# Layer 3 of a four-layer image kernel: its image stage run as two halves of the batch, with another order of steps on each engine

## The edit

The stage takes the batch as two halves of 16 samples (`BH`), named h = 0 and 1; every tile is now 512 columns wide. The inputs are loaded half by half, and the memory that the residual and projected channels use is nine buffers of their own (`ROOM`) instead of mag, fr, ph and fi. Each engine gets a list of steps written out: the spectra of both halves come first in one stretch, then half 0 goes on to its image while DVE and ACT work at half 1's angles, and the projections of half 0 stand between the transforms of half 1. Those first 16 projections share one pair of PSUM banks and wait for the addition before; the last 16 go round over four pairs. The two row transforms of consecutive tiles now share one pair of banks, as do the two spectra. DVE takes over the additions of GpSimd, and no longer waits for the weights ahead of its memset. The stores of half 0's results are issued by SyncE, those of half 1 by ScalarE. The wait helpers, the copies and the arithmetic of each step are as before, on half the columns.

```diff
-TILES = [(s, h) for s in range(SPEC) for h in range(2)]
+TILES = [(s, h) for h in range(2) for s in range(SPEC)]
...
-        tmp = [[sb(f"tmp{n}{i}", [128, NW]) for n in "abcd"] for i in range(2)]
+        tmp = [sb(f"tmp{n}", [128, SPEC, NH]) for n in "abcd"]
...
+        ROOM = 9
+        room = [sb(f"room{i}", [128, L]) for i in range(ROOM)]
+        res = [t[0:C, :] for t in room]
+        ys = [t[C:C + C3, :] for t in room]
...
-            for n in [2, 3, 4, 5, 0, 1]:
-                sp.dma_start(xf[:, n, :], quad(x1d, n)).then_inc(x_in[n], 16)
+            for h in range(2):
+                for n in range(2, 6):
+                    sp.dma_start(xf[:, n, half(h)], quad(x1d, n)[:, half(h)]).then_inc(x_in[n][h], 16)
+            for n in range(2):
+                for h in range(2):
+                    sp.dma_start(xf[:, n, half(h)], quad(x1d, n)[:, half(h)]).then_inc(x_in[n][h], 16)
...
+            def load_x3(b):
+                if b >= ROOM:
+                    sp.wait_ge(o_out[b % ROOM], 16 * (b // ROOM))
+                    sp.sem_inc(waits_passed)
+                sp.dma_start(res[b % ROOM], x3d[b]).then_inc(res_in[b % ROOM], 16)
+            def load_y(b):
+                sp.dma_start(ys[b % ROOM].rearrange("c (h w) -> c h w", w=WW), y24d[:, :, b, :]
+                             ).then_inc(ys_in[b % ROOM], 16)
+            for b in range(ROOM):
+                load_x3(b)
+            sp.wait_ge(y_out[0], 16 * 6)
+            for b in range(ROOM):
+                load_y(b)
+            for b in range(BH):
+                sp.wait_ge(added, b + 1)
+                sp.dma_start(out[b], res[b % ROOM]).then_inc(o_out[b % ROOM], 16)
+                n = b + ROOM - 2
+                if n >= ROOM:
+                    load_x3(n)
+                    if n < BH:
+                        load_y(n)
+            sp.wait_ge(y_out[1], 16 * 6)
+            for n in range(BH, BH + ROOM - 2):
+                load_y(n)
+            for n in range(BH + ROOM - 2, NB):
+                load_x3(n)
...
+            def rows(h, s):
+                i = at(h, s)
+                m = DFT_FRAC if s < FRAC else DFT_FFT
+                if i:
                     pe.wait_ge(rows_turned, 2 * i)
+                pe.wait_ge(x_in[2 + s][h], 16)
+                x = xf[:, 2 + s, half(h)]
+                mm(bank[0][:, 0:NH], [(dft[:, m, :], x)])
+                mm(bank[1][:, 0:NH], [(dft[:, m + 1, :], x)]).then_inc(rows_done, 1)
+            def spectrum(h, s):
+                i = at(h, s)
+                pe.wait_ge(rows_turned, 2 * (i + 1))
+                if i:
+                    pe.wait_ge(spec_copied, 2 * i)
+                complex_product(2, DFT_FRAC if s < FRAC else DFT_FFT,
+                                zt[i % 2][:, 0, :], zt[i % 2][:, 1, :]).then_inc(spec_done, 1)
...
+            def project(b):
+                pe.wait_ge(ys_in[b % ROOM], 16 * (b // ROOM) + 16)
+                pair = 3 if b < BH else b % 4
+                if b < BH:
+                    if b:
+                        pe.wait_ge(added, b)
+                elif b < BH + 3:
+                    pe.wait_ge(icols_turned, 2 * NT)
+                    pe.wait_ge(image_copied, NT)
                     pe.wait_ge(newspec_done, 2 * NT)
+                else:
+                    pe.wait_ge(added, b - 3)
+                for h in range(2):
+                    last = nc.tensor.matmul(bank[2 * pair + h][0:C, :], c2w[C:C + C3, :],
+                                            ys[b % ROOM][:, HALF * h:HALF * (h + 1)], start=True, stop=True)
+                last.then_inc(conv2_done, 1)
...
+            rows(0, 0)
+            rows(0, 1)
+            spectrum(0, 0)
+            rows(0, 2)
+            spectrum(0, 1)
+            rows(0, 3)
+            spectrum(0, 2)
+            rows(1, 0)
+            spectrum(0, 3)
+            rows(1, 1)
+            plain(0)
+            spectrum(1, 0)
+            rows(1, 2)
+            spectrum(1, 1)
+            rows(1, 3)
+            spectrum(1, 2)
+            plain(1)
+            spectrum(1, 3)
+            for s in range(0, 3):
+                new_phase(0, s)
+            low_and_high(0, 0)
+            new_phase(0, 3)
+            low_and_high(0, 1)
+            new_magnitude(0, 0)
+            new_magnitude(0, 1)
+            icols(0, 0)
+            new_magnitude(0, 2)
+            image(0, 0)
+            icols(0, 1)
+            new_magnitude(0, 3)
+            icols(0, 2)
+            image(0, 1)
+            icols(0, 3)
+            image(0, 2)
+            image(0, 3)
+            low_and_high(1, 0)
+            new_phase(1, 0)
+            project(0)
+            low_and_high(1, 1)
+            project(1)
+            new_phase(1, 1)
+            project(2)
+            new_phase(1, 2)
+            new_magnitude(1, 0)
+            project(3)
+            new_phase(1, 3)
+            project(4)
+            icols(1, 0)
+            project(5)
+            new_magnitude(1, 1)
+            project(6)
+            new_magnitude(1, 2)
+            project(7)
+            icols(1, 1)
+            project(8)
+            new_magnitude(1, 3)
+            project(9)
+            image(1, 0)
+            project(10)
+            icols(1, 2)
+            project(11)
+            icols(1, 3)
+            image(1, 1)
+            project(12)
+            image(1, 2)
+            project(13)
+            image(1, 3)
+            for b in range(14, 32):
+                project(b)
...
+            copy_spectrum(0, 0)
+            squares(0, 0)
+            copy_spectrum(0, 1)
+            squares(0, 1)
+            arctan(0, 0)
+            copy_spectrum(0, 2)
+            squares(0, 2)
+            magnitude(0, 0)
+            copy_spectrum(0, 3)
+            squares(0, 3)
...
+            def finish_image(h):
+                act.wait_ge(image_power, FRAC * (h + 1))
+                fn(xf[:, 2:2 + FRAC, half(h)], xf[:, 2:2 + FRAC, half(h)], ACT.Sqrt).then_inc(image_abs, 1)
+                act.wait_ge(image_copied, SPEC * (h + 1))
+                for n in range(2 + FRAC, 6):
+                    act.dma_start(quad(y24d, n)[:, half(h)], xf[:, n, half(h)]).then_inc(y_out[h], 16)
+                act.wait_ge(image_abs, h + 1)
+                for n in range(2, 2 + FRAC):
+                    act.dma_start(quad(y24d, n)[:, half(h)], xf[:, n, half(h)]).then_inc(y_out[h], 16)
...
             link(V.memset(magp[:, :, :, :], 0.0))
+            def turn_rows(h, s):
+                i = at(h, s)
                 dve.wait_ge(rows_done, i + 1)
                 if i >= 2:
                     dve.wait_ge(spec_done, i - 1)
                 for r in range(2):
+                    V.transpose(zt[i % 2][:, r, :], bank[r][:, 0:NH]).then_inc(rows_turned, 1)
...
+            def angle(h, s):
+                ta, tb, tc, td = (t[:, s, :] for t in tmp)
+                dve.wait_ge(squares_done, at(h, s) + 1)
+                V.tensor_tensor(ta, ta, td, ALU.add).then_inc(power_done, 1)
...
+            for s in range(0, 3):
+                turn_rows(0, s)
+            angle(0, 0)
+            turn_rows(0, 3)
+            angle(0, 1)
+            turn_rows(1, 0)
+            angle(0, 2)
+            turn_rows(1, 1)
+            angle(0, 3)
+            turn_rows(1, 2)
+            quadrant(0, 0)
+            turn_rows(1, 3)
+            apply_masks(0)
+            for s in range(1, 4):
+                quadrant(0, s)
+            for s in range(0, 3):
+                wrap(0, s)
+            mix(0, 0)
+            angle(1, 0)
+            wrap(0, 3)
+            mix(0, 1)
+            angle(1, 1)
+            new_spectrum(0, 0)
+            quadrant(1, 0)
+            turn_image(0, 0)
+            new_spectrum(0, 1)
+            angle(1, 2)
+            new_spectrum(0, 2)
+            add_powers(0, 0)
+            turn_image(0, 1)
+            apply_masks(1)
+            turn_image(0, 2)
+            new_spectrum(0, 3)
+            quadrant(1, 1)
+            add_powers(0, 1)
+            turn_image(0, 3)
+            quadrant(1, 2)
+            angle(1, 3)
+            mix(1, 0)
+            quadrant(1, 3)
+            wrap(1, 0)
+            add(0)
+            mix(1, 1)
+            add(1)
+            wrap(1, 1)
+            add(2)
+            new_spectrum(1, 0)
+            add(3)
+            wrap(1, 2)
+            add(4)
+            wrap(1, 3)
+            turn_image(1, 0)
+            add(5)
+            add(6)
+            new_spectrum(1, 1)
+            add(7)
+            new_spectrum(1, 2)
+            turn_image(1, 1)
+            for b in range(8, 11):
+                add(b)
+            new_spectrum(1, 3)
+            turn_image(1, 2)
+            add(11)
+            add_powers(1, 0)
+            turn_image(1, 3)
+            add(12)
+            add_powers(1, 1)
+            for b in range(13, 32):
+                add(b)
```

More of the change, by code:

```diff
@@ L1067, in layer_3 @@
     NH = NW // 2
+    BH = NB // 2
     NT = len(TILES)
```

(269 more changed lines are left out.)

160 lines of the change are left out of this document (39 added, 121 removed).

## What the kernel has to compute

```python
def _forward(x, ...):                                   # L3
    x1 = _c1x1(x, conv1_w)                              # 96 -> 24 channels
    x_0, x_05, x_1 = (x1[:, :C0], x1[:, C0:C1 - C0], x1[:, C1 - C0:C1])   # 8 channels each
    Fre = _frft2d(x_05.astype(C64), angle)              # fractional Fourier transform
    mag, pha = (jnp.abs(Fre), jnp.angle(Fre))
    mag_out = _c1x1(_c3x3(mag * mask1, mag_s_w, mag_s_b) * mask1
                    + _c1x1(mag * mask2, mag_f_w, mag_f_b) * mask2, mag_w, mag_b)
    pha_out = _c1x1(pha, pha_w, pha_b)
    Fre_out = jax.lax.complex(mag_out * jnp.cos(pha_out), mag_out * jnp.sin(pha_out))
    ifrft = jnp.abs(_frft2d(Fre_out, -angle))
    fre = jnp.fft.rfft2(x_1)
    fm, fp = (jnp.abs(fre), jnp.angle(fre))
    mo, po = _c1x1(fm, conv_1_w, conv_1_b), _c1x1(fp, conv_1_w, conv_1_b)
    x_1o = jnp.fft.irfft2(jax.lax.complex(mo * jnp.cos(po), mo * jnp.sin(po)), s=(H, W))
    x_0o = _c1x1(x_0, conv_0_w, conv_0_b)
    return _c1x1(jnp.concatenate([x_0o, ifrft, x_1o], axis=1), conv2_w)   # 24 -> 96, added to x in the kernel
```

## Baseline

| | |
|---|---|
| time, median of 3 runs | 6049.55 us (6035.68 to 6049.97) |
| the profiled execution's own time | 6041.98 us |
| its span in the profile | 6040.1 us |
| mean granted TensorE clock | 0.927 of full speed |
| busy over the span: TensorE (PE) | 5216.1 us (86%) |
| VectorE (DVE) | 5352.6 us (89%) |
| ScalarE (ACT) | 3157.4 us (52%) |
| GpSimd (POOL) | 5419.5 us (90%) |

### Its profile

The page is one execution under the profiler, slowest core; times in us unless marked ns, Lnnn a source line. Parts: engine busy times, 40 slices in busy tenths (PEclk is TensorE's granted clock), DMA queues, the critical chain, the costliest instruction groups (busy, mean ns, idle before and its releaser), DMA issues. The chain is left out here.

```text
span 6040.1 us, 56211 instructions
## 1 busy us (share of the span) xinstructions
PE 5216.1 (86%) x11680; PEld 2146.5 (36%) x11680; DVE 5352.6 (89%) x4799; ACT 3157.4 (52%) x3575; POOL 5419.5 (90%) x2346
## 2 busy tenths in 40 slices
PE   6889988898889988898898888988998888887558
PEld 2333333333333333333333333333333333332123
DVE  4899999999999999999999999999999999998363
ACT  3555555555555555555555555555555555554220
POOL 4999999999999999999999999999999999999000
PEclk8999999999999999999999999999999999998775
DMA  4454444444544444445434444455354444452107
GB/s 112 118 132 107 111 112 124 120 107 107 132 116 101 116 122 119 112 108 126 122 98 122 114 118 118 103 125 126 96 121 113 119 122 105 118 131 59 45 18 191
DMA packets 287196, 677.27 MB, mean 112 GB/s; under 512 B 126261, under 2 KB 126677, under 8 KB 284597
## 3 DMA queue, kind: packets, MB, share of 16 engines
q1 hardware_dynamic: 283316, 662.14, 44.7%
q10 hardware_dynamic: 3584, 12.58, 0.7%
HBM read 575.86 MB, written 48.23 MB: 103 GB/s over the span
## 5 line engine op out<-in xcount | busy, mean ns | idle before, releaser
L733 POOL TENSOR_TENSOR state<-du,bt 128x1024 f32<-128x1024 f32 x1536 | 3594.2, 2364 | 43.4 <-PE ypsum L476 42.3
L476 PE MATMUL ypsum<-state,ident 128*128 128x512 f32 x6144 | 2969.6, 622 | 270.0 <-POOL state L741 168.4
L690 ACT ACTIVATE decay<-delta,aneg 128x1024 f32<-128x1024 f32 x1536 | 1704.3, 1113 | 1388.1 <-DVE state L964 1027.5
L958 DVE TENSOR_TENSOR_SCAN decay<-decay,state 128x1024 f32<-128x1024 f32 x832 | 1901.0, 2285 | 73.9 <-ACT decay L690 50.3
L476 PEld LDWEIGHTS ypsum<-state,ident 128*128 128x128 f32 x6144 | 1193.6, 199 | 1804.0 <-issue 1435.3
L741 POOL TENSOR_TENSOR state<-state,ct 128x1024 f32<-128x1024 f32 x704 | 1662.8, 2362 | 51.9 <-DVE state L958 50.4
L958 DVE TENSOR_TENSOR_SCAN state<-decay,state 128x1024 f32<-128x1024 f32 x704 | 1604.4, 2279 | 24.8 <-ACT decay L690 24.0
L964 DVE TENSOR_TENSOR state<-decay,ct 128x1024 f32<-128x1024 f32 x832 | 1015.3, 1220 | 63.2 <-DMA ct<-bc_d 2.5
L364 PE MATMUL mp<-xpad,r 96*96 96x512 f32 x1152 | 533.5, 596 | 3.0 <-DVE x L923 1.4
L364 PE MATMUL ma<-yn,selj 128*96 128x512 f32 x768 | 340.2, 592 | 3.2 <-ACT yn L631 2.1
L471 PE MATMUL ypsum<-yn,ident 128*128 128x512 f32 x384 | 232.4, 737 | 104.5 <-ACT yn L631 103.0
(11 more groups left out here) (177 smaller groups left out, 3595.7 us busy)
## 6 DMA issues: line engine op xcount, KB each, us to landing
bt<-bc_d SPq DMA_DIRECT2D x2048, 128.0 KB, 2.9
ct<-bc_d SPq DMA_DIRECT2D x2048, 128.0 KB, 4.4
du<-r SPq DMA_DIRECT2D x192, 128.0 KB, 2.4
bc_d<-r SPq DMA_DIRECT2D x64, 256.0 KB, 3.0
xin<-in_x SPq DMA_DIRECT2D x33, 384.0 KB, 3.9
du<-xrev SPq DMA_DIRECT2D x96, 128.0 KB, 2.4
du<-xwrap SPq DMA_DIRECT2D x96, 128.0 KB, 2.4
x3d<-x SPq DMA_DIRECT2D x32, 384.0 KB, 3.9
```

The costliest lines, as they stand in the source:

```text
L476: last = nc.tensor.matmul(ypsum[:, HALF * h:HALF * (h + 1)], ident[:, :], state[u % STATE_RING][:, HALF * h:HALF * (h + 1)], start=(m == 0 ...
L690: nc.scalar.activation(decay[u % DECAY_RING][:, :], delta[:, j, :], ACT.Exp, scale=aneg[:, j, n:n + 1]).then_inc(exp_done, 1)
L733: nc.gpsimd.tensor_tensor(state[u % STATE_RING][:, :], du[:, j, :], bt[m][:, :], ALU.mult).then_inc(dbu_done, 1)
L958: V.tensor_tensor_scan(h if pool_weighs(u) else d, d, h, 0.0, ALU.mult, ALU.add).then_inc(scan_done, 1)
```

## Measured

Change in run time: -1.5%.

| | before | after |
|---|---|---|
| time, median (4 runs each) | 6043.65 us (6035.68 to 6049.97) | 5947.78 us (5945.40 to 5959.83) |
| ratio | | 0.9846, 95% interval 0.9833 to 0.9860 |
| span of the profiled execution | 6040.1 us | 5958.0 us |

What follows compares the result with a forecast made beforehand. The prediction took the last 400 us to be bound by one engine working at a time. Start 12 + angles 30 + projections 45 - costs 15 = 72 us saved, giving 5978 us, range 5942 to 6020.

Steps and rivals of the forecast that it cites:

- VectorE's start, 12 us: At the stage's start, without DVE's 30.75 us wait for the last weight, the transposes start some 12 us sooner.
- Angles hidden, 30 us: In the 94 us of DVE's angles, half 1's 47 us can run beside PE's matmuls; 30 us counted as hidden.
- Projections among half 1's transforms, 45 us: 16 of 32 projections, 55 of 109.5 us, move between half 1's transforms; they still cost PE time, so 45 counted.
- The tail stays: Between the last image and next projection, the square root, the 8.4 us store and the load stay as they were.
- Costs of 15 us: Shorter tiles, DVE's additions taken from GpSimd, more ScalarE table switches and in-order stalls across the stage cost 15 us.
- The other side: Engines wait in turn, PE stays at clock 0.50, half 1 runs nearly alone: about 6070 us; slower given 0.03.

## Looking back

### Why the time fell, and where the prediction was off

The main cause: work that ran on one engine at a time now runs on two. VectorE's magnitudes and angles, in which TensorE stood still (0 of 20 us busy in a window of that work before, 13 to 17 in three windows after), lie partly under TensorE's spectra and partly under half 0's way to its image. Putting half 0's angles back behind all spectra alone cost 37.1 us, and putting half 1's behind half 0's image alone cost 25.0; projections behind the last image cost 26.6, and VectorE's wait for the weights 12.6. With the four undone together, and every buffer and tile size as after the change, the stage took 406.8 us, against 308.7 with the change and 400.1 before it; the time of the kernel was 1.0002 of that before (0.9991 to 1.0012).

Point by point, the prediction of 72 us saved (5978 us, range 5942 to 6020; measured 5947.78, inside by 6 us):

- **VectorE's start, 12 us.** Forecast from its wait for the last weight. Right, and right that it passes to the end: the first transposes came 10.5 us earlier than before the change, and the wait put back alone cost 12.6 us.
- **Angles hidden, 30 us: the step that failed.** It took half of the 94 us in which VectorE worked at the angles as half 1's, 30 us of it hidden under matmuls, and put what half 0's angles could hide at nothing. But in the changed order VectorE also begins half 0's angles after three row transposes, while TensorE makes the other spectra. Putting half 0's angles back behind all spectra cost 37.1 us, and putting half 1's behind half 0's image 25.0, so the term was worth 62.1 us. For half 1 alone the 30 was near the 25.0.
- **Projections among half 1's transforms, 45 us: too much.** It took 55 us out of the end and charged 10 for the work where it now stands. With all projections put behind the last image, that image came 21.2 us earlier, as TensorE is the limit there (20.00 of 20 us in two windows); and the first 16, 60.7 us long at the end, filled a wait of 13.0 us. The move was worth 26.6 us.
- **"The tail stays": right.** The wait between the last image's copy and the next projection was 12.7 us before and 13.0 after.
- **Costs of 15 us.** Too much. With all four moves undone the stage was 6.7 us longer than before the change, and the time of the kernel the same within its interval, so what stays costs little on balance. VectorE's busy time in the stage grew from 193.8 to 204.2 us. Of that, 8.0 us are the additions that GpSimd did. In the kernel before, three of VectorE's steps that ran beside such an addition took 3.25 to 3.37 us in place of 1.22; the first two lines below are one such pair. No run isolates what that cost. Halving the tile added little: the last two lines are VectorE's reciprocal before and after (count | busy us, mean ns). ScalarE loads its tables 19 times in place of 6, at 1283 ns each; no run isolates what that costs.

```profile
5745.06 2.62 POOL L1372 TENSOR_TENSOR tmpa<-tmpa,tmpb 128x1024 f32<-128x1024 f32 x1 [32.52 <-ACT tmpb L1310]
```
```profile
5745.39 3.37 DVE L1415 TENSOR_TENSOR tmpb<-tmpb,tmpc 128x1024 f32<-128x1024 f32 x1
```
```profile
L1405 DVE RECIPROCAL tmpd<-tmpd 128x1024 f32<-128x1024 f32 x4 | 26.2, 6553 | 0.1
```
```profile
L1543 DVE RECIPROCAL tmpd<-tmpd 128x512 f32<-128x512 f32 x8 | 26.8, 3353 | 0.3
```

The Trainium skill, "Perfetto Trace Analysis", section "Optimizing Scalar/DVE Operations", says that breaking up instructions may let work be completed sooner where these engines cause bubbles on others without being saturated. Here VectorE was saturated in its stretch (19.72 of 20 us in a window before the change), and the measurement decides: the halves alone, with the four moves undone, gained nothing (406.8 us beside 400.1), and with the moves the stage took 308.7.

- **The other side** was named as both halves running one after the other, at 6070 us, a figure that the prediction does not work out. The kernel with the four moves undone is close to that, and took 6047.12 us: without overlap the halves give no gain and lose little.

The mis-sized terms went different ways: 32 too little for the angles, 18 too much for the projections, and 8 too much for the costs (15 for 6.7). They leave some 22 us more than forecast, beside 19 measured (91.3 in place of 72); most of the difference is that the four moves together are worth 3.2 us less than singly. So the mechanism was named rightly, but that the time fell inside the range was partly luck. Had the projections paid the 45 us of the forecast, the time would lie below the range (5947.78 - 18.4 = 5929 us).

### What to carry to other kernels

Read a stage in windows of its own: over the whole span TensorE and VectorE were 86% and 89% busy, and in this stage they took turns. Where two engines take turns, split the batch and write each engine's order so that the slower engine starts on the first tile that is ready, not after the stage before it; ask of each moved piece which engine is the limit where it lands, and charge it there. Then undo the moves one at a time and all at once: only the second shows whether they add up.

### What the runs showed of the hardware

TensorE without a gap can still be at its lower clock. Projections that contract over 24 rows ran at a granted clock of 0.50 (1.2 GHz) for 54.9 us with TensorE busy 54.92 of 55.00 us, and for 109.5 us before the change. The same projections over 120 rows, with weights of zero in the added ones, took 33.5 us for the 16 samples. They ran at 1.00 (2.4 GHz) in the windows from 5892 to 5907 us, and at 0.58 and 0.50 in the windows right behind waits of 8.07 and 3.40 us for transfers (0.85 over the whole stretch). Among matmuls over 128 rows the 24-row projections also ran at 1.00, 1.88 us each by the chain in place of 3.43 (54.94 / 16). The Trainium skill, "TensorE: Matmul & The Clock Gate", section "What's actually happening", says that the default state is throttled and that activity releases the throttle. The trace agrees: 0.50 in a window with TensorE at 0 before the change, 1.00 in windows full of 120-row matmuls. But with 24 rows alone the clock stayed at 0.50 although the profile shows TensorE as busy as at 1.00. What the run changed was the rows that the matmuls used.

The busy share of the DMA engines did not tell which limit held. It was 0.93 at 234 GB/s in a window in which the clock set the pace, and 0.98 at 324 GB/s in one of the run over 120 rows.
